# Zero rows and rows of ones: products over 96 features on all 128 rows of the array

**Profile.** One profiled execution on the slowest core, in us unless ns is written; L12 is line 12 of the kernel. 1 busy time (PEld: TensorE's weight loads), 2 busy tenths in 40 slices (PEclk: granted clock), 3 DMA queues, 4 the chain that ended last, 5 costly groups with the idle time before them and its releaser, 6 DMA issues. The chain is left out here.

```text
span 1308.4 us, 23749 instructions; the slowest of 8 cores (1288.0 to 1308.4 us)
## 1 busy us (share of the span) xinstructions
PE 955.0 (73%) x9292; PEld 791.5 (60%) x9292; DVE 795.8 (61%) x2157; ACT 414.8 (32%) x935; POOL 275.4 (21%) x287
## 2 busy tenths in 40 slices
PE   3167775481499916887788789997788997984639
PEld 1035554271499914666566479996655887964527
DVE  1563789865043326999489749984837864116763
ACT  1143765421122201343322155443226433221011
POOL 0011444422300046544100104441311310000000
PEclk9666876585699956889799699998767785975557
DMA  7206000004300093000000000000000007000000
GB/s 191 67 7 172 1 2 1 1 26 180 109 22 22 20 213 92 12 2 3 1 1 1 1 1 2 2 1 1 1 1 1 1 1 228 1 1 3 5 1 7
DMA packets 23079, 45.88 MB, mean 35 GB/s; under 512 B 7506, under 2 KB 18759, under 8 KB 22167
## 3 DMA queue, kind: packets, MB, share of 16 engines
q1 hardware_dynamic: 21432, 41.21, 11.5%
q0 software_dynamic: 1536, 3.15, 0.8%
HBM read 37.27 MB, written 7.08 MB: 34 GB/s over the span
## 5 line engine op out<-in xcount | busy, mean ns | idle before, releaser
L2018 DVE STREAM_TRANSPOSE a_probs_blocks<-a_scores 32x384 f32<-32x384 f32 x128 | 72.9, 569 | 9.0 <-POOL a_scores L1898 7.5
L635 PE MATMUL psum<-f_xt_slot,f_slot_w 97*128 97x128 f32 (+1 forms) x552 | 67.4, 279 | 0.0
L635 PEld LDWEIGHTS psum<-f_xt_slot,f_slot_w 97*128 97x128 f32 (+1 forms) x552 | 65.4, 195 | 0.5 <-ACT f_xt_slot L666 0.5
L1915 PE MATMUL psum<-a_w,a_xt 97*128 97x384 f32 (+3 forms) x128 | 48.1, 535 | 8.9 <-DVE a_probs_blocks L2052 8.0
L701 DVE TENSOR_TENSOR f_y<-psum,f0b_w 128x192 f32<-128x192 f32 x23 | 8.2, 358 | 67.6 <-PE psum L647 67.6
L647 PE MATMUL psum<-f_slot_w,f_hidden 128*128 128x192 f32 x276 | 48.5, 326 | 0.0
L881 DVE BATCH_NORM_STATS2 bn_stats<-residual 128x6 f32<-128x192 f32 x100 | 35.9, 360 | 19.5 <-POOL residual L1174 16.4
L366 PE MATMUL psum<-f_xt,f_w 97*128 97x256 f32 (+1 forms) x168 | 47.2, 435 | 0.5 <-PEq L1073 0.5
L1926 PE MATMUL psum<-identity,a_qn 128*128 128x128 f32 x96 | 20.4, 370 | 36.1 <-POOL a_qn L1888 36.1
L1915 PEld LDWEIGHTS psum<-a_w,a_xt 96*128 96x128 f32 (+1 forms) x128 | 29.5, 250 | 26.8 <-issue 21.3
L1224 PE MATMUL psum<-a_w,a_xt 97*128 97x384 f32 (+3 forms) x128 | 45.2, 508 | 0.0
(11 more groups left out here) (511 smaller groups left out, 2601.5 us busy)
## 6 DMA issues: line engine op xcount, KB each, us to landing
f0a_w<-in_f0a_w SPq DMA_DIRECT2D x1, 5376.0 KB, 25.2
f0b_w<-in_f0b_w SPq DMA_DIRECT2D x1, 5376.0 KB, 17.4
tok_x<-in_tok_x SPq DMA_DIRECT2D x4, 896.0 KB, 11.5
f_w<-in_f_w SPq DMA_DIRECT2D x1, 3584.0 KB
f2late_w<-in_f2late_w SPq DMA_DIRECT2D x1, 3072.0 KB, 12.2
routed_x<-zeros SPq DMA_DIRECT2D x1, 2208.0 KB, 8.6
routed_y<-f_y SPq DMA_DIRECT2D x23, 96.0 KB, 1.6
f_x_sorted<-routed_x SPq DMA_DIRECT2D x2, 768.0 KB, 7.2
```

The source lines that it names most:

```text
L635: last = pe.matmul(ps[:, 2 + 2 * (s % 2) + f // HALF, f % HALF * P:(f % HALF + 1) * P], w1s[0:r, s % RING, c, f * P:(f + 1) * P], XT[0:r, ...
L1915: last = pe.matmul(ps[:, bank, 0:cols.stop - cols.start], xt[0:r, c, t * P:(t + 1) * P], w["w"][0:r, c, cols], start=(c == 0), stop=(c == ...
L2018: last = dve.transpose(PT[out_rows, t % 2, :, rows], SC[rows, t % 3, :, 32 * c:32 * c + 32])
```

**Old kernel.**

| what | value |
|---|---|
| time, median of 3 runs | 1301.02 us (1293.2 to 1303.1) |
| profiled execution | 1310.16 us, span 1308.4 us (core 2) |
| PE busy | 955.0 us, 73% of the span, 9292 matmuls |
| weight loads (PEld) busy | 791.5 us, 60% |
| VectorE busy | 795.8 us, 61% |
| ScalarE busy | 414.8 us, 32% |
| GpSimd busy | 275.4 us, 21% |
| DMA | 45.88 MB in 23079 packets |
| mean granted TensorE clock, cores 0 to 7 | 0.778, 0.778, 0.773, 0.787, 0.798, 0.809, 0.801, 0.789 |
| core spans | 1288.0 to 1308.4 us |

**Computes.**

```python
h = tok(x, ...)
h = h + L0_attn(layernorm(h), ...)
h = h + L0_ffn(layernorm(h), ...)     # 8 experts, top 1, hidden 768, gelu
h = h + L1_attn(layernorm(h), ...)
h = h + L1_ffn(layernorm(h), ...)     # 3 attention experts
h = h + L2_attn(layernorm(h), ...)    # complex memory, 3 small experts
h = h + L2_ffn(layernorm(h), ...)     # 8 experts, top 2, hidden 512, silu
h = h + L3_attn(layernorm(h), ...)
h = h + L3_ffn(layernorm(h), ...)     # 5 gated experts, top 2, hidden 256
```

```python
gates = softmax(xt @ gate_w + gate_b)
expert_idx = argmax(gates)
for e in range(n_experts):
    h = gelu(xt @ w1[e] + b1[e])
    y = h @ w2[e] + b2[e]
    out = where((expert_idx == e)[:, None], y, out)
```

**Modification.** All the turned activations (in nine stages) become tiles of 128 partitions instead of 97 (or 96). Their rows 96 to 127 are filled with ones by the memset that filled one row before, or, in two places where there is no bias, with zeros by a new memset. The weight arrays get 128 rows instead of 112, zero beyond the bias row. The matmuls then contract over all 128 rows in both chunks. The first token stage and the turning of tiles are as they were. The copies of expert weights in layer 0 take 128 rows. `ones_row`, which one stage loads by DMA, has 32 rows instead of one.

```diff
-        XN, XT = k.buffer(mem, "xn_tiles", [P, OWN, D]), k.buffer(mem, "xt_tiles", [C + 1, OWN, NC, P])
+        XN, XT = k.buffer(mem, "xn_tiles", [P, OWN, D]), k.buffer(mem, "xt_tiles", [P, OWN, NC, P])
...
-                dve.memset(XT[C:C + 1, :, :, :], 1.0).then_inc(ones_ready.sem, 1)
+                dve.memset(XT[C:P, :, :, :], 1.0).then_inc(ones_ready.sem, 1)
...
-                                    r = C + 1 - c
-                                    last = pe.matmul(ps[:, (n % ring) * per_chunk + m, 0:N], w[0:r, e, c, f * P:(f + 1) * P],
-                                                     xt[0:r, c, bass.ds(g * N, N)], start=(c == 0), stop=(c == NC - 1))
+                                    last = pe.matmul(ps[:, (n % ring) * per_chunk + m, 0:N], w[:, e, c, f * P:(f + 1) * P],
+                                                     xt[:, c, bass.ds(g * N, N)], start=(c == 0), stop=(c == NC - 1))
...
-                dve.tensor_copy(own1[:, s % RING, :], w1[0:C + 1, bass.ds(expert[s], 1), :]).then_inc(w1_copied.sem, 1)
+                dve.tensor_copy(own1[:, s % RING, :], w1[:, bass.ds(expert[s], 1), :]).then_inc(w1_copied.sem, 1)
...
     def ones(self, sp):
-        sp.dma_start(self.xt[C:C + 1, :, :], self.k.dram["ones_row"]).then_inc(self.ones_ready.sem, 16)
+        sp.dma_start(self.xt[C:P, :, :], self.k.dram["ones_row"]).then_inc(self.ones_ready.sem, 16)
...
-    G, GT, RT = sb("weighed", [P, 2, W1]), sb("weighed_t", [C, 2, 2 * KE, P]), sb("rg_t", [KE, 2, P])
+    G, GT, RT = sb("weighed", [P, 2, W1]), sb("weighed_t", [P, 2, 2 * KE, P]), sb("rg_t", [KE, 2, P])
...
+            dve.memset(GT[C:P, :, :, :], 0.0)
...
-def by_chunk(w, bias=None):
+def by_chunk(w, bias=None, height=P):
...
-    a = np.zeros((ROWS, NC, n), np.float32)
+    a = np.zeros((height, NC, n), np.float32)
```

More of the change, by code:

```diff
@@ L213, in _ @@
                         for c in range(NC):
-                            r = C + 1 - c
-                            last = pe.matmul(ps[:, OWN + len(outs) * t + n, 0:dst.shape[2]], XT[0:r, t, c, :], w[0:r, c, :],
+                            last = pe.matmul(ps[:, OWN + len(outs) * t + n, 0:dst.shape[2]], XT[:, t, c, :], w[:, c, :],
                                              start=(c == 0), stop=(c == NC - 1))
@@ L447, in moe @@
         sb = lambda name, shape: mem.enter_context(k.nc.sbuf_tensor(f"{tag}_{name}", shape, F32))
-        xt, W = sb("xt", [C + 1, NC, OWN * P]), sb("weights", [P, k.T, E])
+        xt, W = sb("xt", [P, NC, OWN * P]), sb("weights", [P, k.T, E])
         route_tiles(k, tag, W[:, :, :], xt, alongside)
@@ L580, in slot_experts @@
     chunk_of = lambda s: sum(s >= end for _, end in CHUNKS)
-    own1, own2 = sb("slot_w1", [C + 1, RING, NC * FF]), sb("slot_w2", [P, RING, NF * D])
-    XS, XT = sb("x_sorted", [P, SLOTS, D]), sb("xt_slot", [C + 1, 2, NC, P])
+    own1, own2 = sb("slot_w1", [P, RING, NC * FF]), sb("slot_w2", [P, RING, NF * D])
+    XS, XT = sb("x_sorted", [P, SLOTS, D]), sb("xt_slot", [P, 2, NC, P])
     hid, Y = sb("hidden", [P, 2, NF * P]), sb("y", [P, YRING, D])
@@ L633, in first @@
                     for c in range(NC):
-                        r = C + 1 - c
                         last = pe.matmul(ps[:, 2 + 2 * (s % 2) + f // HALF, f % HALF * P:(f % HALF + 1) * P],
-                                         w1s[0:r, s % RING, c, f * P:(f + 1) * P], XT[0:r, s % 2, c, :], start=(c == 0), stop=(c == NC - 1))
+                                         w1s[:, s % RING, c, f * P:(f + 1) * P], XT[:, s % 2, c, :], start=(c == 0), stop=(c == NC - 1))
                     if f % HALF == HALF - 1:
@@ L930, in __init__ @@
         sb = lambda name, shape: mem.enter_context(k.nc.sbuf_tensor(f"f1_{name}", shape, F32))
-        self.XN, self.xt, self.VG = sb("xn", [P, 2, D]), sb("xt", [C + 1, NC, TOK]), sb("vg", [P, T, D + 32])
+        self.XN, self.xt, self.VG = sb("xn", [P, 2, D]), sb("xt", [P, NC, TOK]), sb("vg", [P, T, D + 32])
         self.W, self.prod = sb("w", [P, T, 3]), sb("prod", [P, 4, 3, 32])
@@ L968, in values @@
         for c in range(NC):
-            r = C + 1 - c
-            last = pe.matmul(self.k.ps[:, self.VALUES_BANK, 0:D + 32], self.xt[0:r, c, t * P:(t + 1) * P], self.w["wvg"][0:r, c, :],
+            last = pe.matmul(self.k.ps[:, self.VALUES_BANK, 0:D + 32], self.xt[:, c, t * P:(t + 1) * P], self.w["wvg"][:, c, :],
                              start=(c == 0), stop=(c == NC - 1))
@@ L1005, in __init__ @@
         self.k, self.XN, self.W, self.E = k, XN, W, W.shape[2]
-        self.XR = k.buffer(mem, "x_turned", [C + 1, 2, NC, P])
+        self.XR = k.buffer(mem, "x_turned", [P, 2, NC, P])
         self.norm = GroupNorm(k, "t")
@@ L1011, in ones @@
     def ones(self, dve):
-        dve.memset(self.XR[C:C + 1, :, :, :], 1.0).then_inc(self.ones_ready.sem, 1)
+        dve.memset(self.XR[C:P, :, :, :], 1.0).then_inc(self.ones_ready.sem, 1)
     def normalise(self, eng, t):
@@ L1039, in score @@
         for c in range(NC):
-            r = C + 1 - c
-            last = pe.matmul(self.k.ps[:, self.SCORE_BANK, self.E * t:self.E * t + self.E], self.XR[0:r, t % 2, c, :],
-                             self.k.w["f0"]["router"][0:r, c, :], start=(c == 0), stop=(c == NC - 1))
+            last = pe.matmul(self.k.ps[:, self.SCORE_BANK, self.E * t:self.E * t + self.E], self.XR[:, t % 2, c, :],
+                             self.k.w["f0"]["router"][:, c, :], start=(c == 0), stop=(c == NC - 1))
         last.then_inc(self.scored.sem, 1)
@@ L1068, in route_tiles @@
     with ExitStack() as mem:
-        XR = k.buffer(mem, "x_turned", [C + 1, 2, NC, P])
+        XR = k.buffer(mem, "x_turned", [P, 2, NC, P])
         xn = k.buffer(mem, "xn_pair", [P, 2, D])
@@ L1091, in score @@
                     for c in range(NC):
-                        r = C + 1 - c
-                        last = pe.matmul(ps[:, 2, E * t:E * t + E], turned(t, r)[:, c, :], router[0:r, c, :], start=(c == 0), stop=(c == NC - 1))
+                        last = pe.matmul(ps[:, 2, E * t:E * t + E], turned(t, P)[:, c, :], router[:, c, :], start=(c == 0), stop=(c == NC - 1))
                     last.then_inc(scored.sem, 1)
@@ L1110, in _ @@
             def _(dve):
-                dve.memset(xt[C:C + 1, :, :], 1.0)
-                dve.memset(XR[C:C + 1, :, :, :], 1.0).then_inc(ones_ready.sem, 1)
+                dve.memset(xt[C:P, :, :], 1.0)
+                dve.memset(XR[C:P, :, :, :], 1.0).then_inc(ones_ready.sem, 1)
                 norm.vector(dve)
@@ L1135, in rotary_attention @@
         sb = lambda name, shape: mem.enter_context(nc.sbuf_tensor(f"a1_{name}", shape, F32))
-        XN, XT = sb("xn", [P, 2, D]), sb("xt", [C + 1, 2, NC, P])
+        XN, XT = sb("xn", [P, 2, D]), sb("xt", [P, 2, NC, P])
         by_cos, by_sin = sb("by_cos", [P, 2, 2 * D]), sb("by_sin", [P, 2, 2 * D])
@@ L1222, in qkv @@
                         for c in range(NC):
-                            r = C + 1 - c
-                            last = pe.matmul(dst, XT[0:r, t % 2, c, :], w["w"][0:r, c, cols], start=(c == 0), stop=(c == NC - 1))
+                            last = pe.matmul(dst, XT[:, t % 2, c, :], w["w"][:, c, cols], start=(c == 0), stop=(c == NC - 1))
                     last.then_inc(qkv_in.sem, 1)
@@ L1294, in _ @@
             def _(dve):
-                dve.memset(XT[C:C + 1, :, :, :], 1.0)
+                dve.memset(XT[C:P, :, :, :], 1.0)
                 dve.memset(PB[:, :, :, :], 0.0).then_inc(fixed_ready.sem, 1)
@@ L1414, in queries_and_keys @@
                         for c in range(NC):
-                            r = C + 1 - c
-                            last = pe.matmul(ps[0:n, 3 + t % 2, slot * P:(slot + 1) * P], w["wqk"][0:r, c, first:first + n],
-                                             xt[0:r, c, t * P:(t + 1) * P], start=(c == 0), stop=(c == NC - 1))
+                            last = pe.matmul(ps[0:n, 3 + t % 2, slot * P:(slot + 1) * P], w["wqk"][:, c, first:first + n],
+                                             xt[:, c, t * P:(t + 1) * P], start=(c == 0), stop=(c == NC - 1))
                         first += n
@@ L1810, in cosine_attention @@
         sb = lambda name, shape: mem.enter_context(nc.sbuf_tensor(f"a0_{name}", shape, F32))
-        xt, OT = sb("xt", [C + 1, NC, TOK]), sb("o_t", [P, 3, TOK])
+        xt, OT = sb("xt", [P, NC, TOK]), sb("o_t", [P, 3, TOK])
         norm = Norm(k)
@@ L1818, in _ @@
                 def _(pool):
-                    pool.memset(xt[C:C + 1, :, :], 1.0).then_inc(ones_ready.sem, 1)
+                    pool.memset(xt[C:P, :, :], 1.0).then_inc(ones_ready.sem, 1)
                 @block.tensor
@@ L1913, in qkv @@
                         for c in range(NC):
-                            r = C + 1 - c
-                            last = pe.matmul(ps[:, bank, 0:cols.stop - cols.start], xt[0:r, c, t * P:(t + 1) * P], w["w"][0:r, c, cols],
```

(43 more changed lines are left out.)

3 lines of the change are left out of this document (1 added, 2 removed).

**Estimate beforehand.** PE was taken to pace about half of the span where the change acts, VectorE or loads the rest. Sum: 1301 + 1 (memset) + 2 (loads) - 5 (clock) = 1299 us, range 1272 to 1315 us.

**After the run.** Run time went down by 1.5%.

| | before | changed | ratio, 95% interval |
|---|---|---|---|
| first comparison, medians of 4 runs | 1299.37 us | 1281.36 us (1275.16 to 1284.03) | 0.9853 [0.9805, 0.9901] |
| repeated beside the experiments | 1295.85 us | 1281.28 us | 0.9891 [0.9861, 0.9922] |

The medians are over all runs, the ratios compare fast runs alone, without those in which one die stood at a lower clock. The change makes the kernel 15 to 18 us faster, 1.1% to 1.5%. The profiled execution of the kernel before had cores 0 to 3 at a clock of 0.81 for 166 to 261 us of their spans, which no core of the seven later profiles had, so its spans are compared on the other die: the median of cores 4 to 7 went from 1289.7 to 1271.5 us, and the median of their mean granted clock from 0.799 to 0.820.

A forecast was written before the change was run, and what follows sets the result against it.

The forecast's parts named there:

- clock term: In stretches with PE busy at clock 0.66 to 0.77, fuller rows gain 15 us at most; a third counted, 5 us.
- load term: Weight arrays grow by a seventh; the largest takes about 3.6 us more to land, mostly hidden; 2 us on the path.
- a product over more rows takes no longer: Expert products take 280 ns over 97 rows, 279 ns over 96; carried on to 128 rows, they add 0 us.
- The new memset: Filling the weighed activations with a new memset may add about 1 us.
- The strongest case for slower: Layer 0 experts fall from clock 1.00 to 0.81, about 105 to 130 us; whole about 1325 us; chance of slower 0.13.

**Why the prediction was right, and where its sum was not.**

The forecast was 1299 us, no change, with a range of 1272 to 1315 us; measured were 1281.36 and 1281.28 us. The range held, but the kernel became faster by 1.1% to 1.5%, to which the forecast gave a chance of 0.30. The sum forecast 2 us less; measured were 15 to 18 us less. The step that failed is the sum, in its terms for the clock (5 us of gain, about 10 measured) and for the loads (2 us of loss, up to 5 us of gain measured). Both erred to the same side, so that the range held is owed to its width, 27 us below the forecast, and not to the sum.

**The main cause is TensorE's clock.** Products that span all 128 rows let the granted clock return from its lower level (1.2 GHz) to its upper one (2.4 GHz) sooner. At the start of the cosine attention PE was busy without a break in both kernels until the clock rose; over 97 and 96 rows the full clock came a median of 15.8 us after the first product (4.0 to 23.5 us over the cores), over 128 rows 3.1 us (2.8 to 4.9). The stage went from 223.3 to 217.5 us. Over a whole execution the clock stood at its lower level for a median of 503 us per core before and for 448 and 461 us in two executions after. With the products over 128 rows and the loads kept as slow as before, the kernel took 0.9923 [0.9893, 0.9954] of the time before, 10 us less. With everything of the change but the 128 rows in the products, it took 1.0009 [0.9981, 1.0038]. With 112 rows it gained 5 us (0.9962 [0.992, 1.0004], so the total alone doesn't show it; the cosine attention does, with 219.8 us) and with 97 rows in both chunks nothing (1.0006); with rows 97 to 127 at zero instead of one the clock came as soon as in the changed kernel.

*The clock term was under-sized.* The prediction said that fuller rows could bring 15 us at most in stretches at 0.66 to 0.77, and counted 5 of them. Measured were 10. It cut them down because the 96- and 97-row products of the layer 0 experts already hold 1.00, so that row fill seemed not to decide. The observation was true and stayed so (20.00 of 20.00 us at 1.00 after), but it showed only that such products keep a clock that is up. How soon it comes up again after a pause is another question, and there the rows count: in the layer 2 mixture the clock falls while PE is nearly idle for 4 us, and with the products over 96 rows it then stayed down through 23.9 or 30.7 us of unbroken work on 9 of 30 cores of four profiled kernels, and for 6.8 us on the others; over 128 rows it was 6.8 us on all 32 cores of four kernels. The rows to look for were those with PE at 4.00 of 4.00 us and the clock at 0.50; the kernel before had 16 us of them in one place on core 4.

The Trainium skill ("TensorE: Matmul & The Clock Gate", "What's actually happening") says that the clock is set by how busy the engine has recently been. The traces agree in that it falls in pauses; they differ in that PE, busy for 4.00 of 4.00 us, stayed at 0.50 for 16 us on core 4, and that the same sequence of products got the clock back in 3 us when they spanned 128 rows. The measurement decides.

*The load term had the wrong sign.* The prediction scaled the loads by their bytes: 112 to 128 rows are a seventh more, so 25.2 us would become 28.8 us, 2 us of it on the path. Instead the load of the layer 0 weights took 23.8 us for 6144 KB. Its packets went from 64 to 48 ns per KB on core 4, and those of the next large one from 66 to 43. With the same bytes cut into transfers of 112 and 16 rows they took 72 and 68 ns per KB again, so it is the shape of the transfer. That kernel took 1286.36 us, against 1281.28 us with one transfer: 5 us, an upper bound for the shape, since the 16 further transfers are in it, and a thin one, since the intervals of the two ratios overlap (0.9923 [0.9893, 0.9954] and 0.9891 [0.9861, 0.9922]). It goes through the rotary attention (157.1 against 151.3 us), whose gathers of routed tokens run on the DMA engines beside the loads: GpSimd waited a median of 18.3 us for them before, 12.2 us after, and 19.0 us with the loads cut in two. The page of the kernel before had a hint that bytes alone don't set the time: 5376 KB over 112 partitions took 25.2 us, and 5376 KB over 128 partitions, at another time, 17.4 us.

The Trainium skill ("DMA: Bandwidth & Descriptors", "The descriptor swizzle") says that in a transfer to 128 partitions each DMA engine writes one port of SBUF. No run here shows which port an engine wrote, in either shape, and so why the transfer to 112 partitions is slower stays open.

*The rest held.* That a product over more rows takes no longer was an extrapolation; 280 ns over 128 rows against 279 and 280 confirms it. The new memset takes 1.3 us, about 1 us was counted. The strongest case for slower, that fuller rows bring the layer 0 experts down to 0.81, did not come: they ran at 1.00. It rested on the 0.81 of the layer 2 mixture, read on core 2; in the same execution core 4 ran that window at 1.00, and none of cores 4 to 7 ever stood at 0.81, so the level didn't come with the stretch.

*What stays open.* The fast loads without the fuller rows brought nothing in total (1.0009), though the rotary attention was shorter by some 2 to 5 us; with the fuller rows they brought up to 5 us. In the profiled execution of that kernel 4 of 8 cores lost 7 to 10 us in the layer 2 mixture to the late clock, and the slowest core sets the time, but that this is always so was not shown. The first comparison's 0.9853 and the second's 0.9891 agree within their intervals.

**What to carry to other kernels.**

Where a trace shows PE busy without a break and the clock still at its lower level, look at how many rows the products span: filling them up to 128, with zeros in one operand, cost no TensorE time here and brought the full clock back sooner. It was measured for float32 products from 96 and 97 rows up, and was worth about 10 us of 1296. Look for it after pauses, not where the clock is already up. Lay out arrays that come by DMA over all 128 partitions even if the last rows are zero; here more bytes landed in less time, worth up to 5 us beside the fuller rows and nothing without them.

**What the hardware showed that was not expected.**

- The time from the first cosine product to the full clock falls with the rows: medians of 15.8, 17.4 and 19.4 us with 97 and 96 or 97 rows, 5.6 us with 112, 3.1 to 4.2 us with 128, and the last also when 31 of the rows hold zeros.
- Packets of equal size took 61 to 72 ns per KB when a load covered 112 partitions and 39 to 51 when it covered 128, in three loads of each of the eight profiled executions, on core 4.
- A memset over one partition takes as long as one over 32: 3507 and 3510 ns for 4096 elements on GpSimd.
- In the profiled execution of the kernel before, cores 0 to 3 stood at 0.81 for 166 to 261 us each, while cores 4 to 7, with the same program, never did. Cores 2 and 3, at 0.81 in the layer 2 mixture, took 124.3 and 123.1 us for it, against 114 us on five others; cores 0 and 1, at 0.81 in the layer 0 experts, took about 18 us more there. None of the seven other profiled executions, two of them over 97 and 96 or 97 rows, had it; what brings it was not found.
